# Weight splits on ScalarE one tile later and in VectorE's order, and the channel sums of one norm on VectorE

## The chip, the cores and the metric

One core of one Trainium2 chip runs the whole program. The metric is device time in microseconds of one launch, from the first to the last instruction on the slowest (here the only) core. Five engines with queues of their own work side by side and wait for each other on semaphores: TensorE (PE), VectorE (DVE), ScalarE (ACT), GpSimd (POOL) and SyncE (SP), the last of which only starts DMAs here. ScalarE and GpSimd start some DMAs too; these stand in their queues between their other instructions.

## The reference

A two-layer vision transformer on 16 images of 36 patches, 576 tokens of width 256, in float32:

```
h = patches(x) @ W_proj.T + b_proj + pos
h = h + attention(norm(h))                    # 16 heads, causal, ALiBi
h = h + ffn0(norm(h))                         # one of 8 experts for each image
h = h + linear_attention_layer(norm(h))       # norm with gain and bias inside, a dense FFN
h = h + moe(norm(h))                          # 8 experts, 2 for each token, plus a shared one
def norm(x): return (x - mean(x)) / sqrt(var(x) + 1e-5)
```

The norm between the second and the third line is "norm 2" below. The expert weights of the last line are a 704x256 gate-and-up matrix and a 256x352 down matrix for each of 8 experts; the shared expert has twice the inner width and is treated as two blocks of the same size.

## The kernel before

**Layout.** Activations stand with features on the 128 partitions, in two chunks of 128 (`CH` = 2), and tokens along the free dimension, in two halves of 288 (`HALVES` = 2, `half(t)`). A sum over features is therefore a matmul: `mean(k, t, src)` multiplies a 128x128 matrix of 1/256 with both chunks and adds them up in PSUM, `variance(k, t)` does the same with the squares. VectorE subtracts the mean (`centre`), ScalarE squares (`square`), TensorE sums, ScalarE forms the inverse root as exp(-0.5 ln) (`inverse_root`, and `inverse_root_twice` for the norm inside the norm), VectorE multiplies (`scale`). `norm_mm`, `norm_act` and `norm_dve` are the semaphores of this exchange, one of each for each half; their values are looked up in `NORM_MM`, `NORM_ACT` and `NORM_DVE`, lists of the steps in order.

**Norm 2.** Half 0 is worked in the last steps of the first FFN's loop over pairs of images (`PAIRS` = 8): in step 7 VectorE adds the FFN's output (`add_ffn(0)`), in step 8 TensorE sums (`mean(2, 0)`) behind `rows_down(6)` and `turn_out(5)`, and in step 9 `variance(2, 0)` follows `rows_down(7)` and `turn_out(6)`. After the loop TensorE does `turn_out(7)`, `reasoned(1)`, `queries(0)` and `mean(2, 1)`; then the loop over pairs of the linear attention begins: `keys_values(0)`, `keys_values(1)`, `variance(2, 1)`, `states(0)`, `keys_values(2)`, `states(1)` and so on. VectorE meanwhile does `scale(3, 0)`, `scale(2, 0)`, `add_ffn(1)`, `slots(0)`, `centre(2, 1)`, `keys(0)`, `keys_sum(0)`, `query_sum(0)`, `keys(1)`, `state(0)`, `keys_sum(1)`. All engines work strictly in the order written.

**Weights in two parts.** TensorE multiplies in float32r, a narrower format, three times (`exact`: high x high, low x high, high x low). So each weight block j is loaded raw by DMA (`load_weights`), ScalarE writes a rounded copy (`split_weights(j, part)` on ScalarE, part 0 the gate-and-up matrix, 128x1408, part 1 the down matrix, 128x768), and the lower part, raw minus rounded, is made over the raw data by GpSimd for j < 6 and by VectorE for the rest. j = 0 and 1 are the shared expert, j = 2 + e is expert e, and `LATE` is a second visit to block 0's down matrix. ScalarE counts its copies in the semaphore `w_hi`; VectorE waits for the count that `high_part_of(j, part)` gives, and takes the parts in the order of `DVE_LOW`, one each tile.

**The tile loop.** The last stage runs over 16 tiles of 128 gathered token rows. In iteration t TensorE transposes the rows of tile t+1 (`turn_rows_in`, L2343), multiplies tile t (`tile_up`, 12 matmuls, L1744 to L1746), transposes the product of tile t-1 (`turn_hidden`, L2376) and multiplies it by the down matrix (`tile_down(t-2)`, 9 matmuls). `turn_rows_in(t)` needs the PSUM bank that `x_high(t-1)` on ScalarE (L1064) and `x_low(t-1)` on VectorE (L1669) read. ScalarE's iteration t is

```
                if 1 <= t < TILES - 1:
                    x_high(t + 1)
                if t < TILES:
                    tile_silu(t)
                if 1 <= t <= TILES:
                    h_high(t - 1)
                if t >= 2:
                    weigh(t - 2)
                if t < 2 * (BLOCKS - 7):
                    split_weights(7 + t // 2, t % 2)
                if t == 0:
                    act.wait_ge(S["down_mm"], SHARED_DOWNS)
                    load_weights(act, 9)
```

and VectorE's is `x_low(t+1)`, `tile_product(t)`, `h_low(t-1)`, `split_weights(*DVE_LOW[t])`. ScalarE starts the DMAs of blocks 7 and 8 right ahead of the loop.

Of the kernel before, what the change touches and what calls it, by code (L numbers as in the profile page):

```python
# [35 lines left out]
ALU = mybir.AluOpType  # L36
# [5 lines left out]
CH = EMB // 128  # L42
HALVES = 2
HT = TOK // HALVES
PAIRS = IMGS // 2
# [50 lines left out]
BLOCKS = len(LOADS)  # L96
LATE = BLOCKS
# [2 lines left out]
PIECES = (4, 2)  # L100
UP_SLOTS = ((0, 1), (2, 3), (5, 6))
DVE_LOW = ((6, 0), (6, 1), (7, 0), (8, 0), (7, 1), (9, 0), (8, 1), (9, 1), (LATE, 1))
LOAD_OF = {e: j for j, (kind, e, _) in enumerate(LOADS) if kind == "expert"}

TWICE = 3


def counts_of(*order):

    return {at: n + 1 for n, at in enumerate(order)}  # L110
# [2 lines left out]
NORM_MM = counts_of(*((what, k) for k in (0, 1, 2, 4, 5) for what in ("mean", "variance")))  # L113
NORM_ACT = counts_of(("square", 0), ("root", 0), ("square", 1), ("root", 1), ("square", 2), ("root", TWICE),
                     ("root", 2), ("square", 4), ("root", 4), ("square", 5), ("root", 5))
NORM_DVE = counts_of(("centre", 0), ("scale", 0), ("centre", 1), ("scale", 1), ("centre", 2), ("scale", TWICE),
                     ("scale", 2), ("centre", 4), ("scale", 4), ("centre", 5), ("scale", 5))

NORM_BANK = ((0, 4), (7, 6), (6, 7), (6, 7), (6, 7), (4, 7))

# [53 lines left out]
def tower(nc, patches, w_proj, w_kqv, cols, consts, consts2, wp1, wp2, w1x, b1x, w2x, b2x, wo,  # L174
          qkv_w, kv_b, out_w, ffn_w1, ffn_w2, route_w, moe_gu, moe_down, out):
    with ExitStack() as ctx:
# [11 lines left out]
        ps = ctx.enter_context(nc.psum_tensor("ps", [128, 8, 512], F32))  # L188


        h = sb("h", [128, CH, TOK])
        xc = sb("xc", [128, CH, TOK])
        sq = sb("sq", [128, CH, TOK])
# [48 lines left out]
        ones_mean = const("mean")  # L242
# [151 lines left out]
        S = {}  # L394
# [45 lines left out]
        def half(t):  # L440
            return slice(t * HT, (t + 1) * HT)
# [44 lines left out]

        def high_part_of(j, part):

            return 2 * BLOCKS + 1 if j == LATE else 2 * j + part + 1

        def load_weights(dma, j):
            kind, e, _ = LOADS[j]
# [232 lines left out]
        def _(act):  # L725
# [219 lines left out]
            def split_weights(j, part):  # L945

                act.wait_ge(raw_in[j % RAW_SEMS], 32 * (j // RAW_SEMS + 1))
                _, hi, raw = weight_part(j, part)
                act.activation(hi, raw, ACT.Copy).then_inc(S["w_hi"], 1)  # L949
# [34 lines left out]
            for s in range(HALVES * DC):  # L984
                t, m = s // DC, s % DC
# [114 lines left out]
            for t in range(TILES + 2):  # L1100
# [5 lines that stand above are left out]
                    h_high(t - 1)  # L1106
                if t >= 2:
                    weigh(t - 2)
                if t < 2 * (BLOCKS - 7):
                    split_weights(7 + t // 2, t % 2)  # L1110
                if t == 0:
                    act.wait_ge(S["down_mm"], SHARED_DOWNS)
                    load_weights(act, 9)
                if t == 2:
                    act.wait_ge(x_out[1], 16 * TOP * RC)
                    act.dma_start(dn0_raw[:, :], moe_down[0]).then_inc(raw_in[LATE % RAW_SEMS], 16)
                if t == 2 * (BLOCKS - 7):
                    split_late()

        @block.vector  # L1120
        def _(dve):
# [7 lines left out]
            def centre(k, t, src):  # L1129

                dve.wait_ge(norm_mm[t], NORM_MM["mean", k])
                mean = ps[:, NORM_BANK[k][t], 0:HT].unsqueeze(1).to_broadcast([128, CH, HT])
                dve.tensor_tensor(xc[:, :, half(t)], src[:, :, half(t)], mean, ALU.subtract).then_inc(norm_dve[t], 1)  # L1133

            def scale(k, t, out_ap, gain=None):

# [143 lines left out]
            def add_ffn(t):  # L1280

                dve.wait_ge(S["wo_mm"], t + 1)
                b = OUT_BANK[t]
                dve.scalar_tensor_tensor(out=h[:, :, half(t)], in0=ps[:, b:b + 2, 0:HT], scalar=0.3,
                                         in1=xs[:, :, half(t)], op0=ALU.mult, op1=ALU.add)\
                   .then_inc(S["ffn_added"], 1)
# [23 lines left out]
            for p in range(PAIRS + 4):  # L1310
                if p == 3:
                    predictor_pick(1)
                    one_hot(1)
                if p + 1 < PAIRS:
                    first_matrix(p + 1)
                if p == 0:
                    scale(1, 1, xn)
                if p >= 4:
                    dve.wait_ge(S["f2_t"], p - 3)
                    src = ps[:, 5, 0:2 * 128].rearrange("p (c i s) -> p c i s", c=CH, i=2)  # L1320
                    dst = rT[:, :, 2 * (p - 4) * SEQ:2 * (p - 3) * SEQ].rearrange("p c (i s) -> p c i s", i=2)
                    for c in range(CH):
                        last = dve.tensor_copy(dst[:, c], src[:, c, :, 0:SEQ])
                    last.then_inc(S["r_ready"], 1)
                if 1 <= p <= PAIRS:
                    dve.wait_ge(S["f1_t"], p)
                    if p >= 3:

                        dve.wait_ge(S["f2_mm"], p - 2)
                    dve.tensor_copy(hgT[:, (p - 1) % 2, :, :],  # L1330
                                    ps[:, 2 + (p - 1) % 2, :].rearrange("p (k n) -> p k n", k=FC))\
                       .then_inc(S["f1_T_ready"], 1)

                if p == 2:
                    predictor_logits(1)
                if 3 <= p < 3 + HALVES:
                    residual(p - 3)

                if p == PAIRS - 1:
                    add_ffn(0)  # L1340
                if p == PAIRS:
                    centre(2, 0, h)

            def slots(t):

                dve.wait_ge(norm_dve[t], NORM_DVE["scale", TWICE])
                dve.wait_ge(S["slot_hi"], t + 1)
                for c in range(CH):
                    last = dve.tensor_tensor(slotted(xp_lo, c, t), tokens_of(c, t), slotted(xp_hi, c, t).bitcast(F32),
                                             ALU.subtract)  # L1350
                last.then_inc(S["slotted"], 1)
# [13 lines left out]
            scale(3, 0, xn, ("g1", "be1"))  # L1365
            scale(2, 0, rT)
            add_ffn(1)
            slots(0)
            centre(2, 1, h)

            def keys(p):

                dve.wait_ge(S["kv_mm"], p + 1)
                if p == 0:
                    dve.wait_ge(S["linear_in"], 48)
                    dve.wait_ge(S["kv_hi"], 1)
                if p >= 2:

                    dve.wait_ge(S["state_mm"], p - 1)
                kv = ps[:, p % 2, :]  # L1380
                dve.tensor_tensor(kf[:, p % 2, 0:EMB], kv[:, 0:EMB], kvb[:, 0:EMB], ALU.add).then_inc(S["k_ready"], 1)
                dve.tensor_tensor(vx[:, p % 2, :, 0:128], kv[:, EMB:].rearrange("p (c n) -> p c n", c=CH),
                                  kvb[:, EMB:].rearrange("p (c n) -> p c n", c=CH), ALU.add).then_inc(S["v2_ready"], 1)
# [48 lines left out]
            for p in range(PAIRS + 2):  # L1432
                if p < PAIRS:
                    keys(p)
                if p == PAIRS:
                    centre(4, 0, xs)
                if p == PAIRS - 1:
                    keys_sum(p)
                    add_linear(0)
                if 1 <= p <= PAIRS:  # L1440
                    state(p - 1)
                if p < PAIRS - 1:
                    keys_sum(p)
                if p == 0:
                    query_sum(0)
                if p >= 2:
                    divide(p - 2)

                if p == 1:
                    scale(3, 1, xn, ("g1", "be1"))  # L1450
                if p == 2:
                    slots(1)
                    scale(2, 1, rT)
                if p == 4:
                    query_sum(1)
# [260 lines left out]
        def _(pe):  # L1716
# [9 lines left out]
                return last  # L1726

            def mean(k, t, src):
                for c in range(CH):
                    last = pe.matmul(ps[:, NORM_BANK[k][t], 0:HT], ones_mean, src[:, c, half(t)], start=(c == 0),  # L1730
                                     stop=(c == CH - 1))
                last.then_inc(norm_mm[t], 1)

            def variance(k, t):

                pe.wait_ge(norm_act[t], NORM_ACT["square", k])
                for c in range(CH):
                    last = pe.matmul(ps[:, NORM_BANK[k][t], 0:HT], ones_mean, sq[:, c, half(t)], start=(c == 0),  # L1738
                                     stop=(c == CH - 1))
                last.then_inc(norm_mm[t], 1)  # L1740

            def exact(bank, whi, wlo, xh, xl, first, final):
# [772 lines left out]
```

## Time and profile before

| | |
|---|---|
| median of 3 runs | 306.61 us (305.97 to 308.62) |
| time of the profiled execution | 308.4 us |
| its span, first to last instruction | 306.6 us |
| mean granted TensorE clock | 0.992 |
| PE busy | 284.7 us, 93% |
| VectorE, ScalarE, GpSimd busy | 63%, 53%, 41% |

The span is that of the profiled execution alone; the 1.8 us between it and that execution's own time lie around it. Engine shares are over the whole span; what binds in a stage is read from the waits and the chain of that stage. In the rows, L followed by a number is a line of the kernel, PE ps L1744 a matmul that line 1744 issues into PSUM, PEld its weight load, ACTq and SPq the queue instructions that start DMAs. A float32 matmul shows as two records.

### The profile page before, as it was taken

What the parts mean: (1) busy time and instruction counts of PE and PEld (TensorE: products, weight loads), DVE (VectorE), ACT (ScalarE), POOL (GpSimd) and SP (SyncE); (2) the same over time, 40 slices, a digit from 0 to 9 for tenths busy, and PEclk for the clock granted to TensorE, in tenths of its full rate; (3) what the DMA queues carried; (4) which work ended last, traced back from release to release, by engine and by line L of the source; (5) the groups of instructions that cost most, each with busy time, mean ns of one, the idle gap of its engine ahead of it and who ended that gap; (6) DMA issues with size and microseconds to landing.
All of it is one profiled execution on the core that took longest, in us unless ns stands there. A gap on an engine that the chain in (4) does not pass through costs nothing.

```text
span 306.6 us, 6602 instructions
## 1 busy us (share of the span) xinstructions
PE 284.7 (93%) x2345; PEld 231.9 (76%) x2345; DVE 193.3 (63%) x430; ACT 163.9 (53%) x321; POOL 126.0 (41%) x128
## 2 busy tenths in 40 slices
PE   7898999999898999999998999899995999999992
PEld 5878876675443556767767988899995999999891
DVE  0754875553768413689968796778485677664236
ACT  2645747763672462657434766476865476444400
POOL 7186377430798001000000089957797134322310
PEclk9999999999999999999999999999999899999998
DMA  7999400007999950900004000093239422221053
GB/s 241 418 440 417 177 3 3 2 2 203 359 201 205 209 97 16 386 36 2 2 0 146 2 0 2 7 394 110 80 99 367 167 70 71 71 84 57 34 165 103
DMA packets 24175, 41.79 MB, mean 136 GB/s; under 512 B 8048, under 2 KB 17880, under 8 KB 23632
## 3 DMA queue, kind: packets, MB, share of 16 engines
q1 hardware_dynamic: 15328, 34.11, 34.5%
q10 hardware_dynamic: 7168, 3.76, 5.8%
q0 software_dynamic: 1648, 3.50, 3.5%
q8 instruction: 20, 0.33, 0.4%
q14 instruction: 11, 0.09, 0.1%
HBM read 31.18 MB, written 10.19 MB: 135 GB/s over the span
## 4 chain that ended last, share of the span: by engine, by line
PE 67%; DVE 11%; ACT 8%; DMA 6%; issue 5%; SPq 2%; DVEq 1%; ACTq 1%; POOL 0%; POOLq 0%
PE ps L1744 10%; PE ps L1745 9%; PE ps L1746 9%; PE ps L1724 4%; PE ps L1730 3%; PE ps L1738 3%; PE ps L1956 3%; PE ps L1987 3%; PE ps L1829 3%; PE ps L1843 3%; PE ps L1807 2%; PE ps L1720 2%; DMA wraw<-moe_down 2%; DMA X<-patches 2%; PE ps L2376 2%
## 5 line engine op out<-in xcount | busy, mean ns | idle before, releaser
L679 POOL TENSOR_TENSOR wslot<-wraw,wslot 128x352 fp32r<-128x352 f32 (+1 forms) x34 | 35.5, 1045 | 2.5
L721 POOL DMA_INDIRECT yd<-yrow,xrow x16 | 17.9, 1119 | 38.9 <-ACT yrow L1086 38.9
L949 ACT ACTIVATE wslot<-wraw 128x1408 fp32r<-128x1408 f32 (+1 forms) x19 | 21.3, 1122 | 3.9 <-DMA wraw<-moe_down 3.0
L1744 PE MATMUL ps<-wslot,xT_hi 128*128 x64 | 22.7, 355 | 0.0
L695 POOL CAST rows<-cst 96x6 uint32<-96x6 f32 x2 | 0.3, 190 | 54.0 <-DVE xlo L1155 54.0
L1745 PE MATMUL ps<-wslot,xT_lo 128*128 x64 | 21.3, 333 | 0.0
L1746 PE MATMUL ps<-wslot,xT_hi 128*128 x64 | 21.2, 332 | 0.0
L1677 DVE TENSOR_TENSOR hp<-sil_t,ps 128x352 f32<-128x352 f32 x16 | 8.3, 521 | 12.7 <-PE ps L1746 5.6
L1956 PE MATMUL ps<-w1a,xn 128*64 x32 | 15.6, 605 | 0.6 <-issue 0.6
L1956 PE MATMUL ps<-w1s,xn 128*64 128x512 f32 x32 | 15.6, 605 | 0.0
L1987 PE MATMUL ps<-w2a,hgT 128*64 x64 | 15.5, 385 | 0.0
L1987 PE MATMUL ps<-w2s,hgT 128*64 128x256 f32 x64 | 15.5, 385 | 0.0
L1744 PE MATMUL ps<-xhi,wslot 128*128 128x288 f32 (+1 forms) x48 | 15.3, 319 | 0.0
L1744 PE MATMUL ps<-wslot,hT_hi 128*128 (+1 forms) x48 | 14.8, 309 | 0.2 <-DVE hT_lo L1685 0.2
L708 POOL DMA_INDIRECT xd<-rows,place x12 | 11.5, 961 | 6.8 <-issue 5.9
L1745 PE MATMUL ps<-xhi,wslot 128*128 128x288 f32 (+1 forms) x48 | 14.1, 295 | 0.0
L1746 PE MATMUL ps<-xlo,wslot 128*128 128x288 f32 (+1 forms) x48 | 14.1, 294 | 0.0
L1078 ACT ACTIVATE hT_hi<-ps 128x384 fp32r<-128x384 f32 x16 | 7.9, 492 | 11.0 <-PE ps L2376 11.0
L735 ACT ACTIVATE sq<-xc 128x576 f32<-128x576 f32 x10 | 6.8, 684 | 12.7 <-DVE xc L1133 12.6
L1720 PE MATMUL ps<-pad 128*128 128x256 f32 x44 | 12.6, 435 | 1.1 <-POOL pad L580 1.1
L1745 PE MATMUL ps<-wslot,hT_lo 128*128 (+1 forms) x48 | 13.4, 280 | 0.0
L1746 PE MATMUL ps<-wslot,hT_hi 128*128 (+1 forms) x48 | 13.4, 279 | 0.0
(299 smaller groups left out, 941.1 us busy)
## 6 DMA issues: line engine op xcount, KB each, us to landing
xd<-pad SPq DMA_DIRECT2D x1, 6144.0 KB, 39.5
wraw<-moe_gu SPq DMA_DIRECT2D x7, 704.0 KB, 6.3
w1a<-w1x SPq DMA_DIRECT2D x1, 4096.0 KB, 16.0
w2a<-w2x SPq DMA_DIRECT2D x1, 4096.0 KB, 25.0
wraw<-moe_down SPq DMA_DIRECT2D x6, 384.0 KB, 5.9
wraw<-moe_gu ACTq DMA_DIRECT2D x3, 704.0 KB, 5.3
xrow<-xd SPq DMA_DIRECT2D x16, 128.5 KB, 2.1
fw<-ffn_w SPq DMA_DIRECT2D x2, 1024.0 KB, 10.6
```

Source lines behind the costliest of these rows:

```text
L679: pool.tensor_tensor(lo[:, piece], raw[:, piece], hi[:, piece].bitcast(F32), ALU.subtract)\
L708: pool.indirect_dma_start(xd, bass.IndirectOffsetOnAxis(place[:, t, k, c:c + 1], 0), tok_rows[t][:, k, c, :], None).then_inc(x_out[t], 16)
L721: pool.indirect_dma_start(yd, bass.IndirectOffsetOnAxis(xrow[t % ROW_SLOTS][:, EMB:EMB + 1].bitcast(U32), 0), yrow[:, t % 2, :], None).the ...
L949: act.activation(hi, raw, ACT.Copy).then_inc(S["w_hi"], 1)
L1720: pe.matmul(ps[:, bank, 0:EMB], pad[:, 0:128], pad[:, :], start=True, stop=True)
L1724: last = pe.matmul(ps[:, bank, 0:HT], w[:, k, 128 * m:128 * m + 128], x[:, k, half(t)], start=(k == 0), stop=(k == ks - 1))
L1730: last = pe.matmul(ps[:, NORM_BANK[k][t], 0:HT], ones_mean, src[:, c, half(t)], start=(c == 0), stop=(c == CH - 1))
L1744: pe.matmul(bank, whi, xh, start=first, stop=False)
L1745: pe.matmul(bank, wlo, xh, start=False, stop=False)
L1746: return pe.matmul(bank, whi, xl, start=False, stop=final)
L1956: pe.matmul(ps[64 * i:64 * i + 64, p % 2, :], xn[:, k, slot(2 * p + i)], up_weights(p, i, k), start=(k == 0), stop=False)
L1987: last = pe.matmul(ps[64 * i:64 * i + 64, 4, 0:EMB], hgT[:, p % 2, k, 64 * i:64 * i + 64], down_weights(p, i, k), start=False, stop=(k == ...
```

## The change

Two edits that don't touch each other.

**Splits.** ScalarE's copies of blocks 7 to 9 were made in tiles 0 to 5 in the order (7,0) (7,1) (8,0) (8,1) (9,0) (9,1), and the late one in tile 6. They are now made in tiles 1 to 6 in the order (7,0) (8,0) (7,1) (9,0) (8,1) (9,1), which is the order of `DVE_LOW`, and the late one in tile 7. VectorE's order and tiles stay. `high_part_of` follows the new order.

**Sums.** For norm 2 VectorE adds the two feature chunks of h (`sum_up`) and, once squared, of the squares (`sum_squares`), so that TensorE sums one chunk instead of two. That is two more VectorE additions of 128x288 and two fewer float32 matmuls in each half. TensorE now waits for these additions.

```
+ACT_HIGH = DVE_LOW[2:-1]
+SUMMED = 2
-NORM_DVE = counts_of(("centre", 0), ("scale", 0), ("centre", 1), ("scale", 1), ("centre", 2), ("scale", TWICE),
-                     ("scale", 2), ("centre", 4), ("scale", 4), ("centre", 5), ("scale", 5))
+NORM_DVE = counts_of(("centre", 0), ("scale", 0), ("centre", 1), ("scale", 1),
+                     ("sum", 2), ("centre", 2), ("squares", 2), ("scale", TWICE), ("scale", 2), ("centre", 4), ("scale", 4), ("centre", 5), ("scale", 5))
...
-            return 2 * BLOCKS + 1 if j == LATE else 2 * j + part + 1
+            if j == LATE:
+                return 2 * BLOCKS + 1
+            return 2 * 7 + ACT_HIGH.index((j, part)) + 1 if j >= 7 else 2 * j + part + 1
...
-                if t < 2 * (BLOCKS - 7):
-                    split_weights(7 + t // 2, t % 2)
+                if 1 <= t <= len(ACT_HIGH):
+                    split_weights(*ACT_HIGH[t - 1])
...
-                if t == 2 * (BLOCKS - 7):
+                if t == len(ACT_HIGH) + 1:
                     split_late()
...
+            def sum_up(t):
+
+                dve.wait_ge(S["ffn_added"], t + 1)
+                dve.tensor_tensor(xc[:, 0, half(t)], h[:, 0, half(t)], h[:, 1, half(t)], ALU.add)\
+                   .then_inc(norm_dve[t], 1)
+
+            def sum_squares(t):
+
+                dve.wait_ge(norm_act[t], NORM_ACT["square", SUMMED])
+                dve.tensor_tensor(sq[:, 0, half(t)], sq[:, 0, half(t)], sq[:, 1, half(t)], ALU.add)\
+                   .then_inc(norm_dve[t], 1)
...
                 if p == PAIRS - 1:
                     add_ffn(0)
+                    sum_up(0)
                 if p == PAIRS:
                     centre(2, 0, h)
+                if p == PAIRS + 1:
+                    sum_squares(0)
...
             add_ffn(1)
+            sum_up(1)
             slots(0)
             centre(2, 1, h)
...
                     keys(p)
+                if p == 0:
+                    sum_squares(1)
...
             def mean(k, t, src):
...
+                if k == SUMMED:
+                    pe.wait_ge(norm_dve[t], NORM_DVE["sum", k])
+                parts = [xc[:, 0, half(t)]] if k == SUMMED else [src[:, c, half(t)] for c in range(CH)]
...
             def variance(k, t):
...
+                if k == SUMMED:
+                    pe.wait_ge(norm_dve[t], NORM_DVE["squares", k])
+                else:
+                    pe.wait_ge(norm_act[t], NORM_ACT["square", k])
+                chunks = 1 if k == SUMMED else CH
```

## Rows read from the trace of the kernel before

**Rows 1.** Waits of PE: who waited for whom, total us, times, longest.

```profile
PE ps L2343 <- DVE xT_lo L1669: 3.3, 1, 3.3
...
PE ps L1744 <- DVE X_lo L1162: 1.7, 1, 1.7
```

**Rows 2.** The chain of waits, 224 to 265 us: start, length, what.

```profile
227.79 6.46 DMA wraw<-moe_down
234.28 0.34 ACT wslot L949
...
235.56 0.38 ACT xT_hi L1064
235.96 0.44 DVE xT_lo L1669
...
236.53 0.44 PE ps L2343 x2
```

**Rows 3.** Timeline of ScalarE, 224 to 262 us; idle time and releaser in brackets.

```profile
229.17 0.90 ACTq L495 DMA_DIRECT2D wraw<-moe_down  x1
...
230.87 0.45 ACT L1071 ACTIVATE sil_t<-ps 128x352 f32<-128x352 f32 x1
234.28 1.38 ACT L949 ACTIVATE wslot<-wraw 128x1408 fp32r<-128x1408 f32 x1 [2.96 <-DMA wraw<-moe_down]
```

**Rows 4.** Timeline of VectorE, 224 to 262 us.

```profile
231.78 2.07 DVE L1461 TENSOR_TENSOR wslot<-wraw,wslot 128x1408 fp32r<-128x1408 f32 x1
235.96 0.42 DVE L1669 TENSOR_TENSOR xT_lo<-ps,xT_hi 128x256 fp32r<-128x256 f32 x1 [2.11 <-ACT xT_hi L1064]
...
241.87 1.61 DVE L1461 TENSOR_TENSOR wslot<-wraw,wslot 128x1408 fp32r<-128x1408 f32 x1
```

**Rows 5.** Timeline of PE: tile_up of tiles 1 and 2, what follows each.

```profile
230.72 0.41 PE L1744 MATMUL ps<-wslot,xT_hi 128*128 x1
...
232.73 0.49 PE L2376 MATMUL ps<-cst,hp 128*128 128x128 f32 x3
...
236.77 0.66 PE L1744 MATMUL ps<-wslot,xT_hi 128*128 x1
...
240.34 0.49 PE L2376 MATMUL ps<-cst,hp 128*128 128x128 f32 x3
```

**Rows 6.** Windows: busy us of PE, PEld, DVE, ACT, POOL; clock, DMA share, GB/s.

```profile
233.20:236.50 3.30, 0.02 (x1) 0.00 (x0) 1.19 (x3) 2.22 (x4) 2.49 (x2) 1.00 1.01 381
...
238.00:239.00 1.00, 1.00 (x6) 1.00 (x5) 0.50 (x2) 0.07 (x1) 0.00 (x0) 0.50 0.85 333
```

**Rows 7.** DMA issues, 197.2 to 198: block 4's first matrix, issue to landing.

```profile
wraw<-moe_gu SPq DMA_DIRECT2D x1, 704.0 KB, 4.0
```

**Rows 8.** Timeline of SP, 190 to 202: first and last of blocks 4 to 6.

```profile
197.90 0.33 SPq L494 DMA_DIRECT2D wraw<-moe_gu  x1
...
200.18 0.49 SPq L495 DMA_DIRECT2D wraw<-moe_down  x1
```

**Rows 9.** The chain of waits, 112 to 140 us.

```profile
118.06 0.97 PE ps L1730 x4
...
127.42 0.97 PE ps L1730 x4
...
131.18 0.98 PE ps L1738 x4
...
134.46 0.44 DVE hg L1388
```

**Rows 10.** Timeline of VectorE, 115 to 141 us.

```profile
126.34 0.82 DVE L1349 TENSOR_TENSOR xp_lo<-xn,xp_hi 128x288 fp32r<-128x288 f32 x2
...
131.15 0.75 DVE L1356 SCALAR_TENSOR_TENSOR q<-xs,q 128x576 f32<-128x576 f32 x1
...
133.30 0.72 DVE L1400 TENSOR_TENSOR kvm<-ps,cst 128x544 f32<-128x544 f32 x1
```

**Rows 11.** Timeline of ScalarE, 115 to 141 us.

```profile
129.21 0.69 ACT L735 ACTIVATE sq<-xc 128x576 f32<-128x576 f32 x1
```

More of the change, by code:

```diff
@@ L1728, in mean @@
             def mean(k, t, src):
-                for c in range(CH):
-                    last = pe.matmul(ps[:, NORM_BANK[k][t], 0:HT], ones_mean, src[:, c, half(t)], start=(c == 0),
-                                     stop=(c == CH - 1))
+                if k == SUMMED:
+                    pe.wait_ge(norm_dve[t], NORM_DVE["sum", k])
+                parts = [xc[:, 0, half(t)]] if k == SUMMED else [src[:, c, half(t)] for c in range(CH)]
+                for part in parts:
+                    last = pe.matmul(ps[:, NORM_BANK[k][t], 0:HT], ones_mean, part, start=(part is parts[0]),
+                                     stop=(part is parts[-1]))
                 last.then_inc(norm_mm[t], 1)
             def variance(k, t):
-                pe.wait_ge(norm_act[t], NORM_ACT["square", k])
-                for c in range(CH):
+                if k == SUMMED:
[3 more added lines that the diff above has]
+                chunks = 1 if k == SUMMED else CH
+                for c in range(chunks):
                     last = pe.matmul(ps[:, NORM_BANK[k][t], 0:HT], ones_mean, sq[:, c, half(t)], start=(c == 0),
-                                     stop=(c == CH - 1))
+                                     stop=(c == chunks - 1))
                 last.then_inc(norm_mm[t], 1)
```

## The prediction

> **What bounds the kernel now.** I read first who TensorE waited for, since it is busy 93% of the span. The longest entry is one wait of 3.3 us of the row transpose (L2343) for VectorE's `x_low` [rows 1]; everything else is under 2 us. The chain of waits tells what lay behind it [rows 2]: the DMA of block 7's down matrix, issued at 227.79, lands at 234.25; ScalarE's copy of block 7 follows at 234.28; then `x_high(2)` at 235.56, `x_low(2)` at 235.96 and the transpose of tile 3's rows at 236.53. ScalarE's own timeline shows the same from its side: after `tile_silu(0)` at 230.87 it sat idle 2.96 us for that DMA, with `x_high(2)` queued behind the copy [rows 3]. VectorE's shows that its part was not the cause: its split of (6,0) ends at 231.78 + 2.07 = 233.85, and it then waits 2.11 us for `x_high(2)` [rows 4]. So one weight copy that nobody needs yet (VectorE takes (7,0) two tiles later, at 241.87) holds up the tile loop.
>
> The stall has a second price. PE's timeline gives `tile_up(1)` from 230.72 to 232.73, 2.01 us, and `tile_up(2)`, the same 12 matmuls, from 236.77 to 240.34, 3.57 us [rows 5]. The windows say why: no PE work from 233.2 on, clock still 1.00; then, with PE busy again, 0.50, that is 1.2 GHz instead of 2.4 [rows 6]. The clock fell after 3.3 us without work. It hardly falls elsewhere (the mean is 0.992), though there is a wait of 1.7 us [rows 1].
>
> For the other edit I read the chain of the norm-2 stage [rows 9]: it runs on PE nearly throughout, and both kinds of norm sum of both halves lie on PE's path, 0.97 us a pair of matmuls. The one place where VectorE and ScalarE end last is `states(1)`, released by `keys_sum(1)` (L1388) at 134.46 + 0.44 = 134.90.
>
> **The splits, step by step.** ScalarE's copy (7,0) moves from tile 0 to tile 1. Its queue is then `tile_silu(0)` to 231.3, the issue of block 9's two DMAs (some 0.8 us, the issue at 229.17 alone took 0.90 [rows 3], a third block behind two others on SP's queue up to 0.49 apiece [rows 8]), so `x_high(2)` runs at about 232.1 to 232.5. VectorE comes to `x_low(2)` only after its split of (6,0), at 233.85, and is late next: 233.85 + 0.42 [rows 4] + the 0.15 us that the hand-over took before (235.96 + 0.42 to 236.53 [rows 2, 4]) = 234.42. Tile 3's rows are turned there instead of at 236.53: 2.1 us. The bounds are 3.3, the whole stall, which VectorE's order excludes, and 0, if ScalarE were held as long by something else; I take 2.1 because it comes from the end of one row. ScalarE's slack in this is 1.3 us (232.1 against 233.45).
>
> The remaining gap is 233.2 to 234.4, 1.2 us, shorter than the 1.7 us wait of [rows 1], and less than half of the one after which the clock fell. So I take the clock to stay up and `tile_up(2)` to cost 2.01 instead of 3.57: 1.56 us [rows 5]. Bounds 0 and 1.56.
>
> Next is tile 3. ScalarE reaches the moved copy at about 233.7 (behind `tile_silu(1)` and `h_high(0)`), waits until 234.25 for block 7, copies to 235.65, and `x_high(3)` ends at 236.05. VectorE's `tile_product(1)`, `h_low(0)` and split (6,1) keep it until 236.1, `x_low(3)` ends at 236.5. PE asks for it only at 234.4 + 3.5 = 237.9, after `tile_up(2)`, `turn_hidden(1)` and `tile_down(0)`. That leaves 1.4 us; if this cover were gone, each microsecond beyond costs one.
>
> Block 9's DMAs are now issued near 231.4 instead of 234.3, while the DMA engines are full (share 1.01, 381 GB/s [rows 6]). Blocks 7 and 8 are ahead of them in the same queue. When SP issued three blocks on end (197.90 to 200.18 [rows 8]), the first matrix still landed after 4.0 us [rows 7]. So I cost block 9's early issue at nothing; what it may delay are row loads with over 3 us to spare. Block 9 itself is copied in tile 4, later than it lands. The DMA of the late down matrix keeps its place in tile 2. The Trainium skill, "DMA: Bandwidth & Descriptors", section "Queues, rings and completion order", says that the DMA engines take a queue's descriptors in order and alternate between queues packet by packet, but that completion is not first in, first out for one issuing engine. By its first half the sum stands; its second half is the licence for the rival on shared bandwidth below.
>
> The other tiles: in tiles 2 to 6 VectorE takes each part one tile after ScalarE makes it, as (7,0) to (9,1) now all are. (8,0), which VectorE wants in tile 3, is still made in tile 2; with the shift alone and the old order it would come in tile 3. ScalarE's tile holds at most 0.4 + 0.5 + 0.5 + 0.4 + 1.4 = 3.2 us of a 3.5 us tile, the same as before. Nothing.
>
> **The sums, step by step.** Removed: one float32 matmul of each sum, four in all, 0.97 / 2 = 0.485 us each [rows 9], 1.94 us of PE. Added: four VectorE additions of 128x288. The trace has no such row of float32 output; the nearest is L1349, two of the same shape in 0.82 us, 0.41 each [rows 10]. The bounds are 0.33 (1.61 us for 1408 columns [rows 4], by columns) and 0.45. I take 0.41.
>
> Half 0: `sum_up(0)` lies between 116.0 and 116.4, and `mean(2, 0)` is first reached at 118.06, so `rows_down(6)` hides it. `centre(2, 0)` comes 0.485 earlier, the squares are done near 120.06, `sum_squares(0)` at 120.5, and PE reaches `variance(2, 0)` near 121.0 behind `rows_down(7)` and `turn_out(6)`. Behind `sum_squares(0)` on VectorE is the copy that `turn_out(7)` needs; it waits for `turn_out(6)` anyway. Gain 0.97.
>
> Half 1: `sum_up(1)` stands ahead of `slots(0)`, for which `keys_values(0)` waits. `slots(0)` was done at 127.16 [rows 10] and would be done at 127.16 - 0.97 + 0.41 = 126.6; PE needs it at 127.42 - 0.97 + 0.485 = 126.9. Gain so far 1.45. `square(2, 1)` on ScalarE is not released by its centre but queued behind the query parts, so it moves only by 0.97, to 128.24 to 128.93 [rows 11]; `sum_squares(1)` follows at 129.1 to 129.5, and `variance(2, 1)` is reached at 131.18 - 1.45 = 129.7. Gain 1.93. But `keys_sum(0)`, `query_sum(0)`, `keys(1)` and `state(0)` are queued behind it on VectorE, end to end: `query_sum(0)` starts near 129.85 instead of 131.15, `state(0)` near 132.0 instead of 133.30 [rows 10]. `keys_sum(1)`, which before waited for ScalarE, now waits for `state(0)`: 132.7 to 133.1 instead of 134.9 [rows 9]. PE, ready at 132.3, idles 0.8 instead of 0.5 us. The stage gains 1.7 to 1.8 us; I take 1.7. The bounds are 1.94, all of PE's saving, and 1.94 - 4 x 0.41 = 0.3, every addition on the path. Behind it all waits up to the tile loop are for engines, not for DMAs of fixed time.
>
> **The sum.** 2.1 + 1.56 + 1.7 = 5.4 us. The profiled execution, 308.4, becomes 303.0, its span 301.2. It stands 1.8 above the median of the runs; for the median, 306.61 - 5.4 = 301.2.
>
> **The rivals.**
> - *The clock falls anyway.* The 1.2 us gap is enough, and the 1.56 us of the slow matmuls is not won: 306.6 - 3.8 = 302.8. Against it speaks the 1.7 us wait with the clock at full. "TensorE: Matmul & The Clock Gate" in the Trainium skill, section "What's actually happening", says that the point at which the clock changes varies with where the work lands in time, so an equal gap need not do the same twice; no run here shows that.
> - *VectorE binds the norm.* If the additions are dearer than the shape suggests, or `slots(0)` or `keys_sum(1)` comes later than worked out, the sums give 0.3 instead of 1.7: 302.6.
> - *Another hold-up of ScalarE.* Its DMA issue is blocked because two blocks are still queued (0.90 at 229.17 hints at it), or block 7 lands late by 1.4 us or more. With half of the 3.7 us of the first edit won: 303.1; with none: 304.9.
> - *Slower: shared bandwidth.* Block 9, issued 3 us early, shares the full DMA engines with blocks 7 and 8, and all land together. Three blocks of 1.09 MB and 0.5 MB of rows at 381 GB/s are 9.9 us, from 228.4 on, with the 2 us of a landing: about 240.3. ScalarE waits in tile 1 until then; PE gets tile 4's rows 2.25 us later (234.28 to 236.53 [rows 2]), at 242.5 instead of 237.9, and pays 4.6 and the slow clock's 1.56 again: 306.6 - 5.4 + 6.2 = 307.4. It decides from a landing at 239.5 on; a loss of over 1% needs 242.6. The order of landing on SP's queue speaks against it.
>
> **How the numbers follow.** The forecast 301.2 has 0.64, its own range 300.4 to 302.1. Clock 0.12, VectorE binds 0.12, hold-up 0.09, slower 0.03. The range, 300.2 to 303.6, takes in the first three cases and part of the fourth. 1% (3.1 us) is about what a measurement of this kernel can tell from no change. Below 303.5 lie the first three and half of the fourth, some 0.9; for steps that I overlooked I give 0.87. Within 1% 0.11, slower 0.02.
>
> **What would show it.** The wait of L2343 for `x_low` shrinks from 3.3 to about 1.2 and is then released behind VectorE's split (6,0), not ScalarE; no idle time for a DMA in front of `tile_silu` on ScalarE, and at most 0.6 in front of (7,0); the granted clock stays 1.00 through `tile_up(2)`, whose 12 matmuls take 2.0 us. In the norm stage L1730 and L1738 show 0.49 for norm 2, and PE waits some 0.8 us in front of `states(1)`. From the start of `mean(2, 0)` to `states(1)` it was 134.90 - 118.06 = 16.8 us [rows 9], and should be 15.1. Wrong if PE waits at tile 4's rows, if block 7 lands after 235.7, or if a wait for the new additions shows on PE.

## The result and the profile after

| | before | after |
|---|---|---|
| median of 20 runs each | 306.44 us (305.47 to 308.95) | 303.37 us (302.41 to 307.22) |
| ratio, 95% interval | | 0.9914 [0.9895, 0.9933] |
| profiled execution, its span | 308.4 us, 306.6 us | 302.9 us, 301.1 us |
| mean granted clock | 0.992 | 0.993 |

The change makes the kernel faster by 0.86%, which is 306.44 x 0.0086 = 2.6 us (2.1 to 3.2 by the interval); the medians differ by 3.1. The forecast was 5.4 us. One of the 20 runs after, of 307.22 us, was over 1.5% above the fastest and is left out of the ratio. The two profiled spans differ by 5.5, and that is the trap of this case: the pair of profiles agrees with the forecast, the runs don't. It agrees in part by luck: 1.0 of the 5.5 us lies ahead of the first step of norm 2 that PE takes, and is not there in a second profile of the changed kernel (behind the table below).

The waits of PE after the change, beside [rows 1] (L2373 is the row transpose, L1691 `x_low`, L1408 `keys_sum`):

```profile
PE ps L2373 <- DVE xT_lo L1691: 0.7, 1, 0.7
...
PE ps L2108 <- DVE hg L1408: 0.5, 1, 0.5
...
PE ps L2373 <- DMA xrow<-xd: 0.3, 1, 0.3
```

The 3.3 us have become 0.7. What had ended them [rows 3] is gone from ScalarE's timeline:

```profile
228.46 0.47 ACTq L499 DMA_DIRECT2D wraw<-moe_down  x1
228.69 0.45 ACT L1075 ACTIVATE sil_t<-ps 128x352 f32<-128x352 f32 x1
229.06 0.39 ACT L1068 ACTIVATE xT_hi<-ps 128x256 fp32r<-128x256 f32 x1
...
231.70 1.37 ACT L953 ACTIVATE wslot<-wraw 128x1408 fp32r<-128x1408 f32 x1
```

The last DMA of block 9 now goes out at 228.46, `x_high(2)` follows `tile_silu(0)` at once, and the copy of (7,0) at 231.70 has no idle time in brackets: block 7 had landed. VectorE, beside [rows 4]:

```profile
229.60 1.87 DVE L1483 TENSOR_TENSOR wslot<-wraw,wslot 128x1408 fp32r<-128x1408 f32 x1
231.39 0.41 DVE L1691 TENSOR_TENSOR xT_lo<-ps,xT_hi 128x256 fp32r<-128x256 f32 x1
```

`x_low(2)` now comes straight behind the split of (6,0), with no idle time: the next thing that is late is VectorE, as forecast. ScalarE was ready for it about 1 us sooner than costed, since the issue of block 9 ran beside its copy of (6,1) and not behind it. PE and its clock, beside [rows 5, 6]; first the timeline of PE from `tile_up(2)` to `turn_hidden(1)`, then the windows (their first PE figure is busy time, the third last figure the clock):

```profile
231.95 0.41 PE L2373 MATMUL ps<-cst,xrow 128*128 128x128 f32 x2 [0.68 <-DVE xT_lo L1691]
232.18 0.42 PE L1774 MATMUL ps<-wslot,xT_hi 128*128 x1
...
234.21 0.49 PE L2406 MATMUL ps<-cst,hp 128*128 128x128 f32 x3
```

```profile
231.00:232.00 1.00, 0.32 (x4) 0.10 (x3) 1.00 (x3) 0.69 (x2) 1.00 (x1) 1.00 1.03 416
232.00:233.00 1.00, 1.00 (x7) 0.95 (x8) 1.00 (x3) 1.00 (x2) 0.92 (x2) 1.00 1.01 381
233.00:234.00 1.00, 1.00 (x8) 1.00 (x7) 1.00 (x1) 0.81 (x3) 0.43 (x1) 1.00 1.10 426
```

`tile_up(2)` takes 234.21 - 232.18 = 2.03 us instead of 3.57, at full clock. The chain of waits of the norm stage, beside [rows 9] (L1756 is the mean, L1768 the variance, L1148 `sum_squares`):

```profile
117.04 0.49 PE ps L1756 x2
...
120.00 0.49 PE ps L1768 x2
...
125.57 0.48 PE ps L1756 x2
...
128.24 0.28 DVE sq L1148
...
131.08 0.63 DVE kvm L1420
131.71 0.01 issue
131.72 0.43 DVE hg L1408
...
132.20 0.73 PE ps L2108 x8
```

Each mean is 0.49 instead of 0.97, and in front of `states(1)` stands VectorE's own queue, `state(0)` (L1420) and then `keys_sum(1)`, as worked out.

To compare executions I cut PE's timeline at four first instructions: `mean(2, 0)`, `states(1)`, the transpose of the first tile's rows (`turn_rows_in(0)`) and `turn_hidden(1)`. The table gives the differences of their starts in us; "stretch" is the last of them, and "landing" is block 7's down matrix from its issue to its landing. For before, the stretch is 240.34 [rows 5] minus 226.94, for after 234.21 - 224.94. The other rows are the experiments below.

| | norm stage | up to the first rows | stretch (tiles 0 to 2) | landing |
|---|---|---|---|---|
| before, as forecast from | 17.04 | 92.00 | 13.40 | 6.5 |
| before again, e1 and e9 | 17.04, 17.06 | 91.96, 92.00 | 10.15, 10.18 | 4.8, 4.8 |
| sums only, e3 | 15.33 | 92.57 | 10.30 | 4.9 |
| mean only, e12 | 16.15 | 92.15 | 10.23 | 4.8 |
| splits only, e2 | 17.04 | 91.98 | 8.89 | 5.2 |
| after, first profile and e10 | 15.33, 15.32 | 92.74, 92.68 | 9.27, 9.33 | 4.8, 5.3 |
| VectorE ahead, e4 | 15.33 | 92.30 | 9.08 | 4.6 |
| VectorE back too, e5 and e11 | 15.32, 15.33 | 92.51, 92.34 | 8.35, 8.32 | 4.8, 4.7 |
| old order, e8 | 15.32 | 92.46 | 9.50 | 4.8 |
| block 7 late, before, e6 | 17.05 | 91.98 | 17.34 | 8.1 |
| block 7 late, after, e7 | 15.34 | 92.58 | 11.65 | 8.6 |

What lies outside these columns varies too, with either kernel. `mean(2, 0)` starts at 117.0 to 117.9 us in the three profiles of the kernel before, at 116.9 and 118.7 in the two of the changed one, and at 120.3 in e2. From the last `turn_hidden` to the end it is 18.4 to 19.4. So the 5.5 us between the first two spans are 1.0 ahead of `mean(2, 0)`, 1.7 in the norm stage, -0.7 up to the first rows, 4.1 in the stretch and -0.6 at the end.

### The profile page after: what moved, and what is told of

Read it like the earlier page. It is cut to its first block, busy times and chain, and to the rows that moved or that the text cites. A ratio compares the mean times of both kernels' runs of the same rounds, so it can differ in the third digit from the quotient of the medians.

```text
span 301.1 us, 6592 instructions
## 1 busy us (share of the span) xinstructions
PE 282.6 (94%) x2337; PEld 228.9 (76%) x2337; DVE 193.6 (64%) x434; ACT 163.5 (54%) x321; POOL 127.1 (42%) x128
## 4 chain that ended last, share of the span: by engine, by line
PE 65%; DVE 13%; ACT 8%; DMA 6%; issue 5%; POOL 2%; ACTq 1%; SPq 1%; DVEq 0%; POOLq 0%
PE ps L1774 8%; PE ps L1776 8%; PE ps L1775 8%; PE ps L2017 4%; PE ps L1746 4%; PE ps L1986 4%; PE ps L1859 3%; PE ps L1756 3%; PE ps L1768 3%; PE ps L1873 3%; PE ps L1837 2%; PE ps L1742 2%; POOL xd L712 2%; PE ps L2406 2%; DMA xd<-rows,place 1%
## 5 line engine op out<-in xcount | busy, mean ns | idle before, releaser
L1774 PE MATMUL ps<-wslot,xT_hi 128*128 x64 | 22.0, 343 | 0.0
L1776 PE MATMUL ps<-wslot,xT_hi 128*128 x64 | 20.7, 323 | 0.0
L1775 PE MATMUL ps<-wslot,xT_lo 128*128 x64 | 20.6, 323 | 0.0
L1699 DVE TENSOR_TENSOR hp<-sil_t,ps 128x352 f32<-128x352 f32 x16 | 8.3, 518 | 10.2 <-PE ps L1776 4.8
```

What stands on the lines that cost most here:

```text
L1774: pe.matmul(bank, whi, xh, start=first, stop=False)
L1775: pe.matmul(bank, wlo, xh, start=False, stop=False)
L1776: return pe.matmul(bank, whi, xl, start=False, stop=final)
```

## The experiments

**The kernel before, again (e1, e9).** No edit.

> The kernel before, unchanged. Theory A (the profiled execution on which the prediction was built paid 1.56 us for the slow clock and some 0.5 us elsewhere that most executions don't): this profile shows a stall of 3.3 us at tile 3's rows too, but the clock may stay at 1.00 through tile_up(2) (2.0 us instead of 3.57), span near 304.6; ratio 1.000. Theory B (the clock falls after every such stall): tile_up(2) takes 3.5 us again; span near 306.6.

> The kernel before, unchanged, for the spread of the landing that the forecast rests on. Theory A (the forecast's execution was a rare one): block 7's down matrix lands 4.6 to 5.3 us after its issue, the row transpose waits 1.4 to 2.0 us for x_low, the granted clock stays at 1.00, and the stretch from the first rows' transpose to the second transpose of the product (turn_hidden(1)) is about 10.2 us. Rival B (the long landing is what this kernel usually does, and the earlier repeat was the exception): landing over 6 us, wait over 3 us, clock at half in tile_up(2), stretch about 13.4 us.

e1: 306.47 us (12 runs), ratio 0.9992 [0.9958, 1.0025]; profiled at 305.3. e9: one run, 304.93 us. The chain of waits of e1, beside [rows 2]:

```profile
227.79 4.76 DMA wraw<-moe_down
232.58 0.34 ACT wslot L949
...
233.86 0.37 ACT xT_hi L1064
234.26 0.43 DVE xT_lo L1669
234.69 0.14 issue
234.83 0.41 PE ps L2343 x2
```

The links are those of [rows 2], the issue even at the same 227.79, but the first is 4.76 us long instead of 6.46, and the transpose waits 1.6 us instead of 3.3. The expectation for e1 had the stall of 3.3 us return and only the clock stay up; the stall was halved as well. The windows show the clock:

```profile
233.00:234.00 1.00, 0.21 (x2) 0.00 (x0) 0.07 (x1) 1.00 (x2) 0.92 (x2) 1.00 1.04 424
234.00:235.00 1.00, 0.17 (x2) 0.20 (x2) 0.74 (x2) 1.00 (x4) 0.94 (x1) 1.00 0.97 366
235.00:236.00 1.00, 1.00 (x8) 0.95 (x7) 1.00 (x3) 0.97 (x2) 0.98 (x1) 1.00 1.10 410
```

It stays at 1.00. e9's chain has the same first link:

```profile
226.93 4.78 DMA wraw<-moe_down
```

With e3 and e12, whose tile loop is that of the kernel before, four of five profiled executions have a landing of 4.8 to 4.9 us and a stretch of 10.15 to 10.30. The one I forecast from is the exception, by 3.2 us. Why its landing took longer no trace shows.

**Each edit alone (e2, e3, e12).** e2 is the changed kernel without the sums, e3 without the new order and place of the splits. e12 is e3 with the mean alone on VectorE:

```
 NORM_DVE = counts_of(...
-                     ("sum", 2), ("centre", 2), ("squares", 2), ("scale", TWICE), ...
+                     ("sum", 2), ("centre", 2), ("scale", TWICE), ...
...
-                if p == PAIRS + 1:
-                    sum_squares(0)
...
-                if p == 0:
-                    sum_squares(1)
...
             def variance(k, t):
...
-                if k == SUMMED:
-                    pe.wait_ge(norm_dve[t], NORM_DVE["squares", k])
-                else:
-                    pe.wait_ge(norm_act[t], NORM_ACT["square", k])
-                chunks = 1 if k == SUMMED else CH
+                pe.wait_ge(norm_act[t], NORM_ACT["square", k])
+                chunks = CH
```

> Only the moved and reordered copies. Theory A: the stall shrinks by 2.1 to 2.6 us and hardly any clock is won in the median: 2.1 to 2.6 us faster, ratio 0.992 to 0.993. Theory B: 3.7 us faster, ratio 0.988. Theory C (the sums bring nothing in the end): all of the 3.1 us of the whole change, ratio 0.990.

> Only the VectorE sums of norm 2. Theory A, with the gain of 1.7 us in the norm stage partly given back where the first gathered rows come by DMA: 0.5 to 1.2 us faster, ratio 0.996 to 0.998. If nothing is given back: 1.7 us, ratio 0.9945. Theory C: ratio 1.000; the profile would show the 1.7 us gained at states(1) and lost again ahead of the first tile.

> The kernel before with the sum over feature chunks on VectorE for the mean of norm 2 alone; its variance stays at two matmuls. Theory A (each addition hides, each matmul removed counts in full): the norm stage from mean(2, 0) to states(1) goes from 17.04 to 16.07 us (minus 2 x 0.485). Before the tile loop some is given back: in the dense expert stage, from the last transpose of the shared expert to the logits, 32.70 us without the sums and 33.03 with all of them. If that is the price of what the sums' four instructions shift, it should show 32.7 to 33.0 here; time about 0.6 us under the kernel before. Rival B (the additions for the squares alone carry the gain, as the mean's stands ahead of slots(0) in half 1): stage about 16.5 us, no difference in time that can be measured.

e2: 304.75 us (6 runs), ratio 0.9915 [0.9885, 0.9945]. e3: 304.60 us (12 runs), 0.9945 [0.9916, 0.9974]; by the ratio nothing is given back, while the profile below shows some given back. e12: 305.49 us (10 runs), 0.9988 [0.9954, 1.0021], no difference that can be measured, where 0.6 us was expected. The norm stage gives the sums exactly: 17.04 to 15.33 with all four, to 16.15 with the two of the mean (0.9, where two matmuls are 0.97). But with all four the way from there to the first rows is 0.3 to 0.8 us longer (91.98 on average without the sums; 92.30 to 92.74, on average 92.5, in the eight profiles with all four). A good 0.3 of it shows at one place, the first hand-over from ScalarE to VectorE in the dense expert stage. In e3, timelines of ScalarE and VectorE:

```profile
163.60 0.47 ACT L989 ACTIVATE ps<-ps,vec 128x288 f32<-128x288 f32 x1 [1.80 <-PE ps L1773]
...
164.53 0.46 DVE L1489 CAST hid_hi<-ps 128x288 fp32r<-128x288 f32 x1 [0.97 <-ACT ps L989]
```

and in e12:

```profile
165.19 0.47 ACT L989 ACTIVATE ps<-ps,vec 128x288 f32<-128x288 f32 x1 [1.80 <-PE ps L1760]
...
165.76 0.46 DVE L1479 CAST hid_hi<-ps 128x288 fp32r<-128x288 f32 x1 [0.62 <-ACT ps L989]
```

VectorE starts 164.53 - 164.07 = 0.46 us behind ScalarE's end in e3 and 0.10 in e12. All eight profiles with all four additions have 0.45 or 0.46, all six others 0.10 or 0.11; e3's chain of waits calls the difference issue:

```profile
164.09 0.03 issue
164.13 0.40 issue
164.53 0.47 DVE hid_hi L1489
```

The code at this place is the same in all of them. The mean's two additions alone don't bring it, all four do; the squares' alone were not run, and why it comes no run here shows. In the changed kernel some of the rest is at the first rows, where PE waits 0.3 us (0.2 in e10) for the DMA of `xrow`.

**VectorE's split of (6,0) elsewhere (e4, e5, e11).** e4 puts it ahead of `x_low(0)`:

```
+            split_weights(*DVE_LOW[0])
             x_low(0)
...
-                if t < len(DVE_LOW):
+                if 1 <= t < len(DVE_LOW):
                     split_weights(*DVE_LOW[t])
```

e5, and e11 as its repeat, take VectorE's parts one tile back as ScalarE's, with (6,1) behind (8,0):

```
-DVE_LOW = ((6, 0), (6, 1), (7, 0), (8, 0), (7, 1), (9, 0), (8, 1), (9, 1), (LATE, 1))
-ACT_HIGH = DVE_LOW[2:-1]
+DVE_LOW = ((6, 0), (7, 0), (8, 0), (6, 1), (9, 0), (7, 1), (8, 1), (9, 1), (LATE, 1))
+ACT_HIGH = ((7, 0), (8, 0), (7, 1), (9, 0), (8, 1), (9, 1))
...
-                if t < len(DVE_LOW):
-                    split_weights(*DVE_LOW[t])
+                if 1 <= t <= len(DVE_LOW):
+                    split_weights(*DVE_LOW[t - 1])
```

> The changed kernel, and VectorE's split of (6,0) moved from tile 0 to ahead of x_low(0), where VectorE idles 2.4 us. If that split is what holds x_low(2) now: the wait of 0.7 us at tile 3's rows goes and the kernel is 0.5 to 1.0 us faster than the changed one, ratio to the kernel before 0.988. If ScalarE or a DMA is late next: no gain over the changed kernel, 0.9914.

> The changed kernel, with all of VectorE's splits one tile later and (6,1) behind (8,0), so that VectorE does no split in tile 0. If its split of (6,0) is what holds x_low(2) now (wait of 0.7 us at tile 3's rows, xr0 to the end of tile_up(2) 9.3 us): the wait goes, that stretch is 8.6 us or less, 0.6 to 0.9 us faster than the changed kernel, ratio to the kernel before 0.988. If something else is late next (ScalarE's queue, a DMA): stretch unchanged.

> The changed kernel, unchanged, to be compared with the next one on the same chip. Theory A: landing 4.6 to 5.3 us, no copy of ScalarE waits for a DMA, stretch about 9.2 us, time 303.3 to 304, 0.8 to 1.1% under the kernel before. Rival B (this kernel too has executions with a late landing and then loses the slack of 1.4 us): stretch over 10 us.

> The version with VectorE's parts one tile back as well, block 6's down matrix after block 8's first part. Theory A (VectorE's split of (6,0) is the next limit of the changed kernel): again a stretch of 8.3 to 8.5 us instead of 9.2, no wait of PE at the third rows, time 0.6 to 1.0 us under the changed kernel. Rival B (its lead in the earlier comparison was chance): same time as the changed kernel within 0.3 us.

e4: 303.46 us (6 runs), 0.9861 [0.9826, 0.9896], with the stretch at 9.08: most of the wait had only moved ahead, between the first two tiles' rows (2.2 us apart instead of 1.46). The ratio is lower than these 0.2 us explain, and the reason is open. e5: 302.65 us (6 runs), 0.9869 [0.9824, 0.9914]. Side by side on one chip, e11 gave 302.73 us, 0.9891 [0.9852, 0.993], and the changed kernel unchanged (e10) 303.65 us, 0.9918 [0.9893, 0.9944]. The intervals overlap, so the times alone don't show a gain; but the 0.9 us between the medians is the 0.9 to 1.0 by which the stretch shortens in both profiles (9.27 and 9.33 to 8.35 and 8.32). VectorE's timeline in e5:

```profile
231.55 0.42 DVE L1691 TENSOR_TENSOR xT_lo<-ps,xT_hi 128x256 fp32r<-128x256 f32 x1
234.40 1.61 DVE L1483 TENSOR_TENSOR wslot<-wraw,wslot 128x1408 fp32r<-128x1408 f32 x1
```

`x_low(2)` comes ahead of the first split of the loop, and PE has no gap; its windows are full on both sides:

```profile
228.00:234.00 6.00, 6.00 (x42) 5.75 (x41) 3.33 (x9) 3.03 (x7) 5.53 (x7) 1.00 0.97 347
```

So the split of (6,0) is what bounds the changed kernel here. e5 has the shortest stretch and the lowest median of this study; by its ratio, e4 can't be told from it, and e4's was taken on another chip than e5's.

**The order alone undone (e8).** The new place, the old order:

```
-ACT_HIGH = DVE_LOW[2:-1]
+ACT_HIGH = ((7, 0), (7, 1), (8, 0), (8, 1), (9, 0), (9, 1))
```

> The changed kernel with the old order (7,0) (7,1) (8,0) (8,1) (9,0) (9,1), only one tile later. VectorE then wants (8,0) and (9,0) in the very tile in which ScalarE makes them and waits about 1.4 us, with x_low queued behind. If that reaches PE: 1 to 2.5 us slower than the changed kernel, ratio 0.995 to 1.000. If VectorE's slack in a tile (3.5 us less 3.1 us of work) and PE's buffers hide it: the same as the changed kernel, 0.991, and the order is worth nothing.

304.55 us (10 runs), 0.9938 [0.9908, 0.9968]: some 0.7 us of the gain is lost, though the interval overlaps that of the changed kernel. The waits of VectorE have a new line, one that neither kernel has:

```profile
DVE wslot L1483 <- ACT wslot L953: 3.3, 2, 1.7
```

VectorE waits for (8,0) and (9,0), made a tile later, and PE behind it: from `turn_hidden(1)` to the last one 48.6 us instead of 47.5.

**Block 7 made late (e6, e7).** In the kernel before (e6) and the changed one (e7) alike:

```
             act.wait_ge(x_out[0], 16 * TOP * RC)
-            load_weights(act, 7)
             x_high(1)
             load_weights(act, 8)
+            load_weights(act, 7)
```

> The kernel before, with the DMAs of block 7 issued behind those of block 8, so that block 7 lands some 3 us later. Theory A (the stall is the landing of block 7 plus 2.25 us, and the clock falls only after a long stall): landing near 236 to 237, stall 4.5 to 6 us, then matmuls at half clock, 3.0 to 5.5 us slower than the kernel before, ratio 1.010 to 1.018. Rival (the stall is something else and the landing only coincides): ratio 1.000 to 1.003.

> The same swap in the changed kernel. Theory A: the copy has moved behind tile 1 and has 1.4 us of slack, so a landing 3 us later costs 0 to 1.5 us against the changed kernel, ratio to the kernel before 0.991 to 0.996, no stall at tile 3's rows beyond 0.7 us and one of at most 1.5 us at tile 4's. Rival (shared bandwidth or the issue holds ScalarE up just as before): 3 us or more slower than the changed kernel, ratio 1.000 or above.

e6: 312.63 us (4 runs), 1.0211 [1.0151, 1.027]. Its row transpose waits 7.2 us, and in the second half of that gap the clock goes to half; the waits of PE, and the window that holds the copy of (7,0):

```profile
PE ps L2343 <- DVE xT_lo L1669: 7.2, 1, 7.2
```

```profile
238.00:240.00 2.00, 0.00 (x0) 0.00 (x0) 0.06 (x1) 1.74 (x3) 0.00 (x0) 0.50 0.29 82
```

e7: 308.22 us (10 runs), 1.0052 [1.0017, 1.0087], 4.2 us slower than the changed kernel by the ratios (1.0052 - 0.9914, of 306). That is more than the 0 to 1.5 us expected, but the landing is also 6.3 us later and not 3. ScalarE, VectorE and PE in e7:

```profile
230.28 0.84 ACT L953 ACTIVATE wslot<-wraw 128x768 fp32r<-128x768 f32 x1 [1.70 <-issue]
...
238.21 1.38 ACT L953 ACTIVATE wslot<-wraw 128x1408 fp32r<-128x1408 f32 x1 [5.04 <-DMA wraw<-moe_down]
```

```profile
231.96 2.04 DVE L1483 TENSOR_TENSOR wslot<-wraw,wslot 128x1408 fp32r<-128x1408 f32 x1
233.91 0.41 DVE L1691 TENSOR_TENSOR xT_lo<-ps,xT_hi 128x256 fp32r<-128x256 f32 x1
```

```profile
232.09 0.55 PE L2406 MATMUL ps<-cst,hp 128*128 128x128 f32 x3
234.47 0.41 PE L2373 MATMUL ps<-cst,xrow 128*128 128x128 f32 x2 [1.83 <-DVE xT_lo L1691]
...
240.46 0.41 PE L2373 MATMUL ps<-cst,xrow 128*128 128x128 f32 x2 [0.60 <-DVE xT_lo L1691]
```

```profile
233.00:234.00 1.00, 0.00 (x0) 0.00 (x0) 1.00 (x2) 0.17 (x1) 1.00 (x1) 1.00 1.04 400
...
236.00:237.00 1.00, 1.00 (x6) 1.00 (x5) 0.09 (x1) 0.00 (x0) 0.00 (x0) 0.50 1.08 425
```

Counted from the first rows' transpose, block 7 lands 11.4 us on in e6, where it was 5.6 in e1: 5.7 later, and the stretch is 7.2 us longer, 5.6 of it wait and most of the rest clock. In e7 it lands 12.0 us on instead of 5.7, 6.3 later, and the changed kernel loses 2.3 us in the stretch and 1.3 behind it, 3.6 in all: the other 2.7 are its slack.

The two parts of the 3.6 have different causes. The gap of 1.83 us in the stretch is not a wait for block 7. The swap puts both blocks' DMA issues ahead of ScalarE's copy of (6,1), which starts 4.1 us after the first rows' transpose instead of 3.0 (227.94 - 224.94 in after); `tile_silu(0)` and VectorE's split of (6,0) follow later, and `x_low(2)` comes straight behind that split. Only the second gap, 0.60 us, waits for block 7's copy. It is what ends last, 2.3 us behind the landing, so the 3.6 us in all do measure the late landing, and the slow matmuls before it cost nothing of their own.

**What the other profiles show of the clock.** In e7 a gap of 1.83 us came before a fall of the clock. Near the start of e12, PE waited longer than that, and the clock stayed (timeline of PE, then a window in the gap):

```profile
9.50 0.40 PE L1758 MATMUL ps<-X_hi,wp_hi 128*128 128x288 f32 x1 [2.24 <-DVE X_lo L1169]
```

```profile
8.00:9.00 1.00, 0.00 (x0) 0.00 (x0) 0.65 (x2) 0.87 (x3) 0.00 (x0) 1.00 1.06 368
```

e5 has a wait of 2.17 us there, also at 1.00. In e2 it fell in the first FFN, where no wait just before it is over 0.78 us:

```profile
78.74 0.66 PE L1976 MATMUL ps<-cst,hg 128*128 128x128 f32 x4 [0.78 <-ACT hg L905]
```

```profile
81.00:82.00 1.00, 1.00 (x6) 0.35 (x4) 1.00 (x1) 0.91 (x1) 1.00 (x1) 0.50 1.05 309
```

e1 has the same wait of 0.78 us at the same place and keeps the clock. The length of one gap does not decide it.

## Why the prediction was right or wrong

**The step that failed** is "The splits, step by step": the size of its terms 2.1 (the stall) and 1.56 (the clock), together with the last line of the sum, "for the median, 306.61 - 5.4 = 301.2". Their mechanism holds: against the very execution they were read from, the stretch went from 13.40 to 9.27, 4.1 us, where 3.7 was forecast. But the landing of 6.46 us in [rows 2] was taken for a property of the kernel. Four further executions of the same tile loop landed in 4.8 to 4.9, stalled 1.6 to 1.7 us and kept the clock. They show in place of the two terms: stretch 10.2 (mean of the four) to 9.3, 0.9 us (1.3 in e2, the splits without the sums), and nothing for the clock. There was a sign of it on the page: the profiled execution stood 1.8 us above the median of the runs, and the prediction subtracted all of a gain sized in it from that median. The text says itself that a landing in a burst of three blocks took 4.0 us [rows 7], though of another matrix, the first of its burst; with block 7 landing after 4.8 the stall would have been worked out at 1.6.

**The gap of PE** was forecast at 1.2 us and is 0.68. VectorE's split of (6,0) ended 6.5 us after the first rows' transpose instead of 6.9: it started 0.2 sooner and took 1.87 us instead of the 2.07 of [rows 4]. In e10 it took 2.14 and the gap was the same. That (6,0) is late next was right (e5, e11). That the clock would stay up was right too, but the reason given, a gap shorter than one that left it up, is no safe one: the length of one gap does not decide it. And in four of the five executions there was no fall to be rescued from.

**The slack for block 7** is real, but not the 1.4 us forecast: no copy waits for a DMA in after, and e7 measures 6.3 - 3.6 = 2.7 us of slack. The forecast reckoned from the landing of 6.46 us; that much later, some 1.0 would be left.

**Block 9's early issue cost nothing that shows**: block 7 lands after 4.6 to 5.3 us in the seven profiles with it and unswapped blocks, and after 4.8 to 4.9 in the four usual ones without it. It needs to land 2.7 us later before it costs anything. The rival on shared bandwidth is out. The Trainium skill, "DMA: Bandwidth & Descriptors", section "Queues, rings and completion order", has the engines take a queue's descriptors in order; e6 and e7 agree, since block 7 lands after 8.1 and 8.6 us once it is issued behind block 8.

**The order** was costed at nothing "with the shift alone and the old order it would come in tile 3"; e8 shows that the new order is worth 1.1 us of the shift in its profile.

**The sums** give 1.71 us in the norm stage (1.7 forecast), by the steps as written; the additions took 0.46 and 0.45 us instead of 0.41, and the wait at `states(1)` is 0.5 where 0.8 was expected. Missed was that some of it is given back behind the stage. "Behind it all waits up to the tile loop are for engines, not for DMAs of fixed time" is wrong: the first rows' DMA is one such wait, 0.3 us, and 0.35 goes at VectorE's late start in the dense expert stage. Net 1.7 - 0.7 = 1.0 in the changed kernel; over all eight profiles with the sums 0.5 is given back.

**The sum that the profiles give** is 0.9 + 1.7 - 0.7 = 1.9 us; the measured 2.6 has an interval from 2.1 to 3.2. The difference would be filled if executions like the one forecast from, where the edit is worth 3.2 us more, are one in five as among the five profiles (0.6 us in the mean). That is argued and not shown; five profiles say little of a share, and executions differ as much elsewhere: the start of `mean(2, 0)` alone by 3.4 us over all profiles, with 2.3 us between e2 and e1, in step with e2's fall of the clock. Nor do the edits alone add up to the whole: 0.85% for the splits and 0.55% for the sums against 0.86% for both, a difference of 0.54% where the intervals leave some 0.5%. How the 2.6 is divided stays open to about 1 us; the sign of each part is not in doubt except for e12.

**The rivals.** "The clock falls anyway" did not occur in either profile of the changed kernel. The Trainium skill, "TensorE: Matmul & The Clock Gate", section "What's actually happening", says that the point of the change varies with where work lands in time; the traces agree in so far as an equal gap need not do the same twice: a fall after 1.83 us (e7), none after 2.17 and 2.24 (e5, e12). "VectorE binds the norm" and "Another hold-up of ScalarE" named times near the measured one (302.6, and 303.1 to 304.9), for reasons that didn't occur. The measured time lay within the range, for a reason that isn't among its cases.

## What to carry to other kernels

A stall that one profile shows behind a DMA has the size of that one landing: before a gain is sized from it, compare the landing with the other transfers of its kind. Where the profiled execution stands above the median of the runs, some of what it shows is not the usual: here the 1.8 us above were in the stall, but e2's profile, 1.6 us above its median, had its excess elsewhere. Only a second profile of the unchanged kernel tells which, and it is the cheapest experiment there is. Moving a copy that nobody needs yet to where its data has surely landed is still right: it is worth little in the usual execution and several microseconds in the rare one, and then the next late engine is worth the same move.

## What the runs showed of the hardware

- The same DMA, issued at the same point of the same kernel, took 4.76 us to land in one execution and 6.46 in another, with 1.7 us more of stall, and then the clock at half for some 3.4 us behind that.
- The granted clock stayed at 1.00 through single PE waits of 1.6, 1.7, 2.17 (e5) and 2.24 us (e12), and was at 0.50 after 1.83 (e7), 3.3 and 7.2 us, and in e2 after a stretch with no wait over 0.78. In e7 it was still 1.00 in the gap and fell once PE was busy again, in e6 within the gap.
- With all four additions on VectorE, the last some 35 us earlier, a hand-over from ScalarE whose code is unchanged took 0.45 or 0.46 us in all eight profiles; without the squares' two it took 0.10 or 0.11 in all six.
